# Decoder layer with spectral attention: one block for both halves, alternating banks at the end, a regrouped setup and a new order

## The chip, the core and the metric

The kernel runs on one core of a Trainium2 chip. Its five engines (TensorE or PE for matmuls, with its weight loads shown as PEld; VectorE or DVE; ScalarE or ACT; GpSimd or POOL; SyncE or SP, which here issues every DMA) each run their own stream of instructions and wait for each other through semaphores. The metric is the device time of one execution in microseconds (us), as the median of several runs.

## The reference

The input is 32 batches of 256 tokens of width 256, with a context of the same shape. Three residual parts follow each other, each behind a layer norm:

```python
def unit_projection(x):
    f = jnp.fft.fft(x)
    f = f / (jnp.abs(f) + EPS)
    return jnp.fft.ifft(f).real
...
    query = unit_projection(jnp.einsum('bsd,ed->bse', x, Wq) + bq)
    ...                                    # keys and values likewise
    s = jnp.cumsum(bind(keys, values), axis=1)
    out = unbind(s, query)                 # bind and unbind: products of spectra
...
    x = x + attn(layernorm(x))
    # cross attention: 16 heads of width 16, Vp = (K Wk + bk) Wv + bv,
    # O = layernorm(Q + softmax(Q K^T / 4) V), O = layernorm(O + gelu(O Wo + bo))
    x = x + xattn(layernorm(x), ctx)
    # feed forward: xr, xk mix a token with the one before it,
    # sigmoid(xr W_r) * (relu(xk W_k)^2 W_v)
    x = x + ffn(layernorm(x))
```

(Lines that begin with # stand for code of the reference that is left out; `layernorm` is the row-wise norm without weights.)

## The kernel before

Only one batch is worked on by each piece of code at a time, but many pieces are in flight: `attention` is a software pipeline over the batches. Each engine has a function `step(st)`, a list written out by hand of pieces with an offset: `exp_scores(st, 7, 5)` in step t works on batch t − 5. The steps run from −2 to 36; those from 7 to 27 are a hardware loop, the ones ahead of it fill the pipeline, the ones behind it drain it. The order of work on an engine is the order of that list; what else holds a piece back is the semaphores that it waits for.

Of a batch, the first part (spectra) goes: layer norm (`x_moments`, POOL's `inv_std`, `normalise`), transpose `turn_h`, the split of the transposed rows into a high and a low part (`h_high` on ACT, L757; `h_low` on DVE, L1005), spectra (`spec_0`, `spec_1`, `spec_q`), their copies and squares on ACT (`spectrum_out`, `square`), their magnitudes, the products (`kv_mult`, `g_mult`), a cumulative sum over tokens and the inverse. The second part goes: projections to q and k, which POOL and SP send through DRAM into the layout by heads (`q_low` at L1223 writes `q_parts`, `store_q` writes them to DRAM, `stack_q` at L357 loads `q_stack`); scores in two passes over 8 pairs of heads, one (`max_scores`, L633) into the two banks `n_pair` for the row maxima, which DVE takes (L1025), one (`exp_scores`, L650) into `t_pair` for the exponentials, which ACT takes (`exps`, L734); the products with the values (`attend`, L668) in two halves; ACT copies the result (`oT`, L765), PE turns it (`turn_o0`, `turn_o1`, L586), DVE divides (`take_heads`, L1036 and L1040), and POOL adds the query (`add_heads`, L1295).

Ahead of the steps stands a setup: PE multiplies the weights by the Fourier matrix (L713, into `psum[0..2]`) and the biases by it (L719, from `abw`, which DVE makes at L1183); DVE adds both (`transform`, L1147 and L1149); ACT and DVE split the sum `wf` in a high and a low part. POOL meanwhile writes rows of ones into `k_stack` (L1324), which the exponent pass needs.

Behind the steps stand a barrier of all engines, the clearing of the semaphores and a second barrier (L1330 to L1332). Then `feed_forward` runs as a block of its own on tiles of its own, also a pipeline with `step(st)`, offsets −1 to 4 over the same 32 batches: its first work is to load `o` (L1406) and the weights, to load ACT's table for gelu (L1554), and to normalise (`f_on`, L1504), turn (`f_onT`, L1545) and multiply by `f_wo` (L1455 the bias, L1440 the product).

## Time and profile before

| | |
|---|---|
| median of 3 runs (lowest to highest) | 1222.59 us (1222.08 to 1222.78) |
| the profiled execution | 1222.45 us, of which the span of its instructions is 1220.1 us |
| granted TensorE clock, mean over the span | 0.954 |
| PE busy | 1118.5 us (92%), 8868 matmuls |
| DVE busy | 1030.2 us (84%) |
| ACT busy | 907.2 us (74%) |
| POOL busy | 583.6 us (48%) |

An engine's busy share is a mean over the whole span; the attention ends near 918 us and the feed forward begins near 923 us, and what bounds a stretch is read in that stretch.

### The profile page before, as it was taken

To read this page: it belongs to the slowest core of one execution; us is meant where nothing else is said; L and a number is where in the kernel's file an instruction comes from. 1 tells how busy PE (TensorE), PEld (TensorE's weight loads), DVE (VectorE), ACT (ScalarE), POOL (GpSimd) and SP (SyncE) were. 2 spreads that over 40 slices of the span, in tenths; PEclk is the share of its full clock that TensorE was granted. 3 is DMA by queue.
4 is the path that set the end of the run, shared out by engine and by line. 5 is a ranking of instruction groups with operands and counts; after the bars stand their busy time and mean duration, and the time that the engine had idled before them with its cause. 6 is when DMAs were issued, how large, how long until landed. Compare 5 with 4: busy or idle time off the path is not lost. (4 is left out here: it accounts for less than half of the span.)

```text
span 1220.1 us, 27874 instructions
## 1 busy us (share of the span) xinstructions
PE 1118.5 (92%) x8868; PEld 886.8 (73%) x8868; DVE 1030.2 (84%) x2333; ACT 907.2 (74%) x1479; POOL 583.6 (48%) x974
## 2 busy tenths in 40 slices
PE   4578999999999999999999999988773999999997
PEld 3466777777777777777777777775432788888886
DVE  6668999999999999999999999996502898898985
ACT  1555788988888888888888888885442676776764
POOL 4354445544455445554455445552102556565562
PEclk8878999999999999999999999998866999999999
DMA  4055677557765677657775677655303222323221
GB/s 128 18 130 116 148 161 171 134 135 160 158 164 126 150 158 164 143 127 161 157 173 125 143 158 161 149 119 138 69 12 121 70 87 94 103 78 103 91 82 44
DMA packets 135738, 150.42 MB, mean 123 GB/s; under 512 B 10112, under 2 KB 115072, under 8 KB 135680
## 3 DMA queue, kind: packets, MB, share of 16 engines
q1 hardware_dynamic: 135680, 149.70, 51.2%
q8 instruction: 30, 0.49, 0.2%
q14 instruction: 28, 0.23, 0.1%
HBM read 89.37 MB, written 60.29 MB: 123 GB/s over the span
## 5 line engine op out<-in xcount | busy, mean ns | idle before, releaser
L1025 DVE TENSOR_REDUCE neg_max<-n_pair 128x4 f32<-128x1024 f32 x256 | 311.8, 1218 | 34.0 <-PE n_pair L633 33.8
L734 ACT ACTIVATE probs<-t_pair 128x1024 f32<-128x1024 f32 x256 | 263.0, 1027 | 92.6 <-PE t_pair L650 73.0
L633 PE MATMUL n_pair<-k_stack,q_stack 48*128 48x256 f32 x1024 | 127.1, 326 | 17.1 <-DVE neg_max L1025 13.9
L650 PE MATMUL t_pair<-q_stack,k_stack 51*128 51x256 f32 x1024 | 122.9, 319 | 13.6 <-ACT probs L734 8.7
L668 PE MATMUL bank<-probs,v_sb 128*32 128x256 f32 x2048 | 134.1, 406 | 0.0
L633 PEld LDWEIGHTS n_pair<-k_stack,q_stack 48*128 48x128 f32 x1024 | 78.4, 187 | 59.4 <-issue 24.0
L1295 POOL TENSOR_TENSOR o_sb<-q_rows,heads 128x256 f32<-128x256 f32 x64 | 46.8, 732 | 143.9 <-DVE heads L1040 143.8
L565 PE MATMUL bank<-wf,hT 128*128 128x512 f32 x384 | 111.4, 429 | 4.4 <-DVE hT L1005 2.6
L650 PEld LDWEIGHTS t_pair<-q_stack,k_stack 51*128 51x128 f32 x1024 | 80.0, 192 | 48.1 <-issue 24.3
L1203 POOL TENSOR_TENSOR var_eps<-moments,eps_sb 128x2 f32<-128x2 f32 x64 | 14.4, 226 | 179.0 <-DVE moments L960 179.0
L668 PEld LDWEIGHTS bank<-probs,v_sb 128*32 128x32 f32 x2048 | 60.9, 115 | 49.8 <-issue 9.7
L565 PEld LDWEIGHTS bank<-wf,hT 128*128 128x128 f32 x384 | 72.0, 201 | 26.0 <-DVE hT L1005 8.7
L1671 POOL TENSOR_TENSOR f_rstd<-f_var_eps,half_neg 128x2 f32<-128x2 f32 x96 | 76.5, 797 | 4.5
L1223 POOL TENSOR_TENSOR q_parts<-qT,q_parts 128x512 fp32r<-128x512 f32 x32 | 41.4, 1292 | 70.7 <-ACT q_parts L739 70.7
L1479 PE MATMUL bank<-f_xk,f_wk 128*128 128x256 f32 x256 | 60.7, 380 | 4.3 <-DVE f_xk L1585 4.3
L1683 POOL TENSOR_TENSOR f_diff<-f_hT 128x512 f32<-128x512 f32 x32 | 33.3, 1041 | 65.1 <-ACT f_hT L1515 65.1
L1440 PE MATMUL n_pair<-f_wo,f_onT 128*128 128x256 f32 x256 | 63.6, 393 | 0.0
L1440 PE MATMUL bank<-f_wv,f_k 128*128 128x256 f32 x256 | 60.6, 380 | 0.0
L1440 PE MATMUL bank<-f_wr,f_xr 128*128 128x256 f32 x256 | 60.5, 379 | 0.0
L525 PE MATMUL bank<-idft_sb,gT 128*128 128x256 f32 x384 | 54.9, 294 | 3.9 <-DVE gT L996 3.9
L1664 POOL TENSOR_TENSOR f_var_eps<-f_moments,eps_sb 128x2 f32<-128x2 f32 x96 | 31.1, 323 | 56.1 <-DVE f_moments L1576 56.1
L525 PE MATMUL bank<-wv_sb,k_parts 128*128 128x256 f32 x384 | 57.8, 301 | 0.0
(167 smaller groups left out, 2953.3 us busy)
## 6 DMA issues: line engine op xcount, KB each, us to landing
k_scratch<-k_parts SPq DMA_DIRECT2D x32, 512.0 KB, 2.8
q_scratch<-q_parts SPq DMA_DIRECT2D x32, 512.0 KB, 3.3
k_stack<-k_scratch SPq DMA_DIRECT2D x64, 256.0 KB, 5.3
q_stack<-q_scratch SPq DMA_DIRECT2D x64, 256.0 KB, 6.5
x_sb<-in_x SPq DMA_DIRECT2D x32, 256.0 KB, 6.4
cT<-in_ctx SPq DMA_DIRECT2D x32, 256.0 KB, 7.0
k_stack<-k_scratch SPq DMA_DIRECT2D x64, 128.0 KB, 4.1
q_stack<-q_scratch SPq DMA_DIRECT2D x64, 128.0 KB, 7.1
```

The source lines that it names most:

```text
L525: last = pe.matmul(bank[:, s * D:(s + 1) * D], left[:, part, c, s * P:(s + 1) * P], right[:, other, c], start=(start and s + c + part + ot ...
L565: last = pe.matmul(bank[:], hT[:, part, c, first:first + P], w.wf[:, other, c, 0:2].rearrange("p i n -> p (i n)"), start=(c + part + other ...
L633: last = pe.matmul(n_pair[:, 512 * c + s * S:512 * c + (s + 1) * S], q_stack[rows, r, j, s * P:(s + 1) * P], k_stack[rows, r, j], start=Tr ...
L650: last = pe.matmul(t_pair[:, 512 * c + s * S:512 * c + (s + 1) * S], k_stack[rows, r, j, s * P:(s + 1) * P], q_stack[rows, r, j], start=Tr ...
L668: last = pe.matmul(pv_bank[32 * j:32 * j + 32, (g % 2) * S:(g % 2 + 1) * S], v_sb[:, st.slot(off), s, h], probs[:, h % 8, s], start=(s == ...
L734: act.activation(probs[:, 2 * (j % 4):2 * (j % 4) + 2].rearrange("p h s n -> p (h s n)"), t_pair[:], ACT.Exp, scale=SOFTMAX_SCALE).then_in ...
L1025: v.tensor_reduce(neg_max[:, st.slot(off), :, 2 * j:2 * j + 2].rearrange("p s c -> p c s"), n_pair[:].rearrange("p (c s n) -> p c s n", c= ...
L1223: pool.tensor_tensor(q_parts[:, LO], qT[:], q_parts[:, HI], ALU.subtract).then_inc(q_lo, 1)
L1295: pool.tensor_tensor(o_sb[:, :, cols], q_rows[:, r, :, cols], heads[:, half].rearrange("p s h d -> p s (h d)"), ALU.add) \
L1440: last = pe.matmul(bank[:, s * D:(s + 1) * D], left[:, c, s * P:(s + 1) * P], right[:, c], start=(first and s == 0 and c == 0), stop=(c == ...
L1479: last = pe.matmul(k_bank[:, m * S:(m + 1) * S], wk[:, c, m * P:(m + 1) * P], xk[:, c], start=(m == 0 and c == 0), stop=(c == DC - 1), ski ...
L1671: pool.tensor_tensor(rstd[:, n], var_eps[:, n], w.half_neg[:], ALU.pow).then_inc(rstd_done[n], 1)
```

## The change

The change has four parts.

1. `feed_forward` no longer has a block, tiles or semaphores of its own. It returns five functions, one for each engine, which the attention's block calls. Its tiles are views of tiles that the attention uses early in a batch (`old`: `x_sb`, `sq`, `probs`, `spec` and others), its semaphores are the attention's and count on from there (`base=B`), and barrier and clearing are gone. A part of it called the head is placed inside the attention's last steps: SP loads three batches and the weights in step B + 3, DVE and POOL make the statistics of the first batch in step B + 4, ACT loads the table and normalises that batch behind the last batch's last exponentials, PE turns it behind the last `attend`. The rest starts behind the last `turn_o1`, once `heads_done` of the last batch is set.
2. For the last batch, `exp_scores` of odd pairs write into `n_pair` instead of `t_pair`; each waits for the exponentials two pairs back instead of one.
3. In the setup the ones are written by ACT (two ACTIVATE from `one`) instead of POOL; 48 matmuls of zeros stand ahead of PE's first; DVE normalises the first batch ahead of `transform`, the casts come first in it and `h_low` of the first batch comes inside it; `wf` is split in three pieces; the bias products go to other banks; `biases()` moves into `h_low` of batch 1.
4. The steps of the loop have a new order on every engine, as the diff shows.

In the diff, `in_turn` is true for the last batch, and `tiles_free` waits until the last batch's `o_set`, `q_lo`, `x1b_done` and store of x1 are done. Lines that are only indented anew are left out.

```diff
@@ Step: counts of semaphores that go on from the attention @@
-    def __init__(self, t, i=None, batches=B):
+    def __init__(self, t, i=None, batches=B, base=0):
...
+        return self.base + (min(n, self.batches) if self.i is None else R * self.i + n)
...
@@ SyncE @@
             def step(st):
-                store_x1(st, 2)
+                if st.i is None and st.t == B + 3:
+                    tiles_free(sp)
+                    ffn.sync(sp, head=True)
                 load_x(st, -2)
                 store_o(st, 5)
+                store_x1(st, 2)
                 store_k(st, 1)
                 store_m(st, 3)
                 stack_m(st, 3)
-                store_q(st, 1)
                 stack_k(st, 1)
+                store_q(st, 1)
                 stack_q(st, 1)
                 load_c(st, -1)
@@ TensorE @@
-                if j > 0 or st.past(off):
+                if j > 0 and in_turn(st, j, off):
+                    pe.wait_ge(max_done[-1], B)
+                    if j > 1:
+                        pe.wait_ge(exp_done[j - 2], B)
+                elif j > 0 or st.past(off):
                     pe.wait_ge(exp_done[j - 1], st.after(off, int(j == 0)))
+                pair = n_pair if in_turn(st, j, off) and j % 2 else t_pair
...
+                if half == 1 and st.i is None and st.t - off == B - 1:
+                    pe.wait_ge(o_set, B)
+                    pe.wait_ge(v_done, B)
+                    pe.wait_ge(mT_done, B)
+                    ffn.tensor(pe, head=True)
...
             def step(st):
-                max_scores(st, 3, 3)
                 exp_scores(st, 7, 5)
+                max_scores(st, 3, 3)
...
-                max_scores(st, 5, 3)
                 exp_scores(st, 2, 4)
+                max_scores(st, 5, 3)
...
+            pe.wait_ge(zeros_set, 1)
+            for _ in range(SPARE):
+                pe.matmul(psum[3][:, 0:P], max_parts[:, 0], max_parts[:, 1], start=True, stop=True)
             pe.wait_ge(first_in, 16 * FIRST_LOADS)
...
             run_steps(pe, step, FIRST_STEP, LOOP_FIRST, LOOP_STEPS, END_STEP)
+            pe.wait_ge(heads_done[0], B)
+            pe.wait_ge(heads_done[1], B)
+            ffn.tensor(pe, head=False)
@@ ScalarE @@
+                if j == PAIRS - 1 and st.i is None and st.t - off == B - 1:
+                    tiles_free(act)
+                    ffn.scalar(act, head=True)
...
             def step(st):
+                spectrum_out(st, 1, 0)
+                square(st, 1, 0)
                 exps(st, 7, 5)
-                spectrum_out(st, 2, 0)
-                square(st, 2, 0)
                 turned_hi(st, 1, "turn_g", gT, "inverse", gT_hi)
+                square(st, 2, 0)
                 exps(st, 0, 4)
-                exps(st, 1, 4)
                 values_out(st, 1, 5)
+                spectrum_out(st, 2, 0)
                 log_squares(st, 0)
+                exps(st, 1, 4)
                 magnitudes(st, 0)
+                v_out(st, 2)
                 exps(st, 2, 4)
                 log_magnitudes(st, 0)
-                v_out(st, 2)
...
-                q_high(st, 1)
                 exps(st, 6, 4)
-                spectrum_out(st, 1, -1)
-                square(st, 1, -1)
+                q_high(st, 1)
...
-            act.wait_ge(setup_v, WF_DONE - 3)
-            act.activation(w.wf[:, HI], wf_raw, ACT.Copy).then_inc(setup_a, 1)
+            act.wait_ge(setup_g, 6)
+            for c in range(DC):
+                rows = side(c, 32, 32)
+                act.activation(k_stack[rows].rearrange("p r h n -> p (r h n)"),
+                               w.one[rows].to_broadcast([32, R * HP * S]), ACT.Copy).then_inc(ones_set, 1)
+            h_high(Step(-1), -1, first=True)
+            for i in range(3):
+                act.wait_ge(setup_v, 10 + 3 + 1 + i)
+                act.activation(w.wf[:, HI, :, i], wf_raw[:, :, i], ACT.Copy).then_inc(setup_a, 1)
@@ VectorE @@
+                if st.i is None and st.batch(off) == 1:
+                    biases()
...
             def step(st):
+                if st.i is None and st.t == B + 4:
+                    tiles_free(v)
+                    ffn.vector(v, head=True)
+                x_moments(st, -1)
                 maxima(st, 1, 3)
                 g_mult(st, 1)
                 maxima(st, 2, 3)
-                x_moments(st, -1)
...
                 maxima(st, 4, 3)
+                kv_sums(st, 0)
                 residual(st, 1)
                 x1_moments(st, 1)
-                kv_sums(st, 0)
...
             def transform():
+                chain(v.tensor_copy(w.ident_bf[:], w.ident[:]))
+                chain(v.tensor_copy(w.tri[:], tri_sb))
                 for i in range(3):
-                    v.wait_ge(setup_mm, 4 + i)
-                    chain(v.tensor_copy(shift[:, i], psum[3 + i][:, 0:D]))
+                    v.wait_ge(setup_mm, 4 if i == 0 else 6)
+                    chain(v.tensor_copy(shift[:, i], added[i]))
...
-                chain(v.tensor_copy(w.ident_bf[:], w.ident[:]))
-                chain(v.tensor_copy(w.tri[:], tri_sb))
-                v.wait_ge(setup_a, 1)
-                chain(v.tensor_tensor(w.wf[:, LO], wf_raw, w.wf[:, HI], ALU.subtract))
+                h_low(Step(-1), -1, first=True)
+                for i in range(3):
+                    v.wait_ge(setup_a, 1 + i)
+                    chain(v.tensor_tensor(w.wf[:, LO, :, i], wf_raw[:, :, i], w.wf[:, HI, :, i], ALU.subtract))
...
             first_moments()
+            normalise(Step(-1), -1, 0, x_sb[:, 0], h_sb, "turn_h", h_done, first=True)
...
             step(Step(0))
-            biases()
@@ GpSimd @@
             def step(st):
-                add_heads(st, 0, 5)
+                if st.i is None and st.t == B + 4:
+                    tiles_free(pool)
+                    ffn.gpsimd(pool, head=True)
+                c_low(st, 1)
                 inv_std(st, -1, 0)
+                add_heads(st, 0, 5)
+                q_low(st, 2)
...
-                c_low(st, 0)
-                q_low(st, 1)
...
-            for c in range(DC):
-                pool.memset(k_stack[side(c, 32, 32)].rearrange("p r h n -> p (r h n)").bitcast(F32), 1.0) \
-                    .then_inc(ones_set, 1)
-                pool.wait_ge(ones_set, c + 1)
+            pool.wait_ge(zeros_set, 1)
             run_steps(pool, step, FIRST_STEP, LOOP_FIRST, LOOP_STEPS, END_STEP)
+            ffn.gpsimd(pool, head=False)
...
-    nc.all_engine_barrier()
-    nc.clear_and_free_semaphores(sems)
-    nc.all_engine_barrier()
@@ feed_forward: its tiles, semaphores and banks @@
-def feed_forward(nc, w, psum, x1_dram, o_dram, wo, wr_t, wk_t, wv_t, out):
+def feed_forward(nc, w, psum, old, x1_dram, o_dram, wo, wr_t, wk_t, wv_t, out):
...
+    o = old.x_sb
+    x1b = ring(old.sq[:].rearrange("p s i n -> p (s i n)"))
+    late = old.probs[:].rearrange("p h s n -> p (h s n)")
+    x2, y = (ring(late[:, i * R * ST * D:(i + 1) * R * ST * D]) for i in range(2))
...
+        if head:
+            for b in range(R):
+                sp.wait_ge(old.o_out[b], 16)
+                sp.dma_start(o[:, b], rows_of(o_dram, b)).then_inc(o_in[b], 16)
...
+        if head:
+            pe.wait_ge(on_done, B + 1)
+            turn(on_bank, on, on_turned)
+            return
...
+        if head:
             nc.scalar.preload_act_table_set("gelu_and_others")
+            normalise(Step(0, base=B), 0, 0, o[:, 0], on, on_done)
+            return
```

What the order of instructions shows of it at three places follows. Each row is line, operation, output, inputs and shape, and in brackets the semaphores waited for; line numbers of rows after are those of the changed kernel.

VectorE's setup, from the products of the biases (`probs` holds `wf_raw` and `shift`) to the first `h_low` (`hT`). Before:

```order
L1147 COPY probs<-bank 128x256 [waits setup_mm,w_in]
L1147 COPY probs<-n_pair 128x256 [waits setup_mm,setup_v] x2
L1149 SCALAR_TENSOR_TENSOR probs<-probs,bank 128x2x256 [waits setup_v] x3
L1152 CAST idb_sb<-id_sb 128x128 [waits setup_v]
L1153 CAST tri_r<-sq 128x256 [waits setup_v]
L1155 TENSOR_TENSOR wf<-probs,wf 128x1536 [waits setup_a,setup_v]
L986 TENSOR_SCALAR h_sb<-x_sb,moments,rstd 128x256 [waits rstd_done0,setup_v]
L986 TENSOR_SCALAR h_sb<-x_sb,moments,rstd 128x256
L1005 SCALAR_TENSOR_TENSOR hT<-bank,hT 128x512 [waits hT_hi]
```

After:

```order
L1054 TENSOR_SCALAR h_sb<-x_sb,moments,rstd 128x256 [waits rstd_done0]
L1054 TENSOR_SCALAR h_sb<-x_sb,moments,rstd 128x256
L1218 CAST idb_sb<-id_sb 128x128 [waits w_in]
L1219 CAST tri_r<-sq 128x256 [waits setup_v]
L1222 COPY probs<-bank 128x256 [waits setup_mm,setup_v]
L1222 COPY probs<-t_pair 128x256 [waits setup_mm,setup_v] x2
L1224 SCALAR_TENSOR_TENSOR probs<-probs,n_pair 128x2x256 [waits setup_v] x2
L1224 SCALAR_TENSOR_TENSOR probs<-probs,t_pair 128x2x256 [waits setup_v]
L1075 SCALAR_TENSOR_TENSOR hT<-bank,hT 128x512 [waits hT_hi,setup_v]
L1230 TENSOR_TENSOR wf<-probs,wf 128x2x256 [waits setup_a]
L1230 TENSOR_TENSOR wf<-probs,wf 128x2x256 [waits setup_a,setup_v] x2
```

The normalisation of the first batch (`h_sb`) and the casts went from behind the sum to ahead of it, `h_low` went from the end to ahead of the split of `wf`, and that split became three pieces.

GpSimd in a steady step of the loop, about the step's start (`o_sb` is `add_heads`, `q_parts` is `q_low`, `var_eps` and `rstd` are `inv_std` of the next batch). Before:

```order
L1283 TENSOR_TENSOR x1b<-x,vec 128x512 [waits x1_done,x1_out2]
L1244 TENSOR_TENSOR c_parts<-cT,c_parts 128x512 [waits c_hi]
L1223 TENSOR_TENSOR q_parts<-qT,q_parts 128x512 [waits q_hi,qT_done,q_out2]
L1295 TENSOR_TENSOR o_sb<-q_rows,heads 128x2x128 [waits heads_done0,o_set]
L1203 TENSOR_TENSOR var_eps<-moments,eps_sb 128x2 [waits moments_done0,rstd_done0]
L1207 TENSOR_TENSOR rstd<-var_eps,half_neg 128x2 [waits var_done0,h_done]
```

After:

```order
L1359 TENSOR_TENSOR x1b<-x,vec 128x512 [waits x1_done,x1_out2]
L1320 TENSOR_TENSOR c_parts<-cT,c_parts 128x512 [waits c_hi]
L1279 TENSOR_TENSOR var_eps<-moments,eps_sb 128x2 [waits moments_done0,rstd_done0]
L1283 TENSOR_TENSOR rstd<-var_eps,half_neg 128x2 [waits var_done0,h_done]
L1371 TENSOR_TENSOR o_sb<-q_rows,heads 128x2x128 [waits heads_done0,o_set]
L1299 TENSOR_TENSOR q_parts<-qT,q_parts 128x512 [waits q_hi,qT_done,q_out2]
```

`q_low` now stands behind the first `add_heads`, which waits for `heads_done0`, and behind `inv_std`; before, it stood ahead of both.

ScalarE from the last batch's last exponentials on (`probs` are exponentials, `oT` the copy of the last half; `f_on` and `kv_cross` are the same tile of the feed forward under its two names). Before, with the feed forward's brackets naming reused semaphore numbers:

```order
L734 ACTIVATE probs<-t_pair 128x1024 [waits t_scores5,pv_done0]
L734 ACTIVATE probs<-t_pair 128x1024 [waits t_scores6,pv_done1]
L734 ACTIVATE probs<-t_pair 128x1024 [waits t_scores7,pv_done1]
L765 ACTIVATE oT<-bank 128x512 [waits pv_done3,pe_turn_o1]
L195 UNCONDITIONAL_BRANCH
L1495 UNCONDITIONAL_BRANCH [waits barrier_Pool_Activation_PE_DVE_SP_release]
L1554 ACT_TABLE_LOAD
L1504 ACTIVATE f_on<-f_o,f_shift,f_rstd 128x256 [waits m_out2,x_in1]
```

After:

```order
L791 ACTIVATE probs<-n_pair 128x1024 [waits t_scores5,pv_done0]
L791 ACTIVATE probs<-t_pair 128x1024 [waits t_scores6,pv_done1]
L791 ACTIVATE probs<-n_pair 128x1024 [waits t_scores7,pv_done1]
L1616 ACT_TABLE_LOAD [waits x1b_done,x1_out1,q_lo,o_set]
L1566 ACTIVATE kv_cross<-x_sb,kv_odd 128x256 [waits sq_done0]
L1566 ACTIVATE kv_cross<-x_sb,kv_odd 128x256
L825 ACTIVATE oT<-bank 128x512 [waits pv_done3,pe_turn_o1]
```

The table load and the first normalisation went from behind the barrier to ahead of the last `oT`, and the odd pairs' exponentials read `n_pair`.

## Rows read from the trace of the kernel before

**Rows 1.** Busy time by engine over 122 us of steady loop (window, its length, us busy and instructions, granted clock).

```profile
244.00:366.00 122.00, 121.02 (x1136) 94.00 (x1134) 115.60 (x227) 107.16 (x171) 60.83 (x93) 1.00 0.68 154
```

**Rows 2.** The setup instruction of line L1183 on VectorE (least, median, largest ns).

```profile
L1183 DVE TENSOR_SCALAR probs<-sq,oT x6: 285/286/4345, 9.3 to 15.0; 128x128 f32<-128x128 f32 x6
```

**Rows 3.** The timeline of the setup (start us, duration us, engine, line, operation, [idle before]).

```profile
3.11 10.48 POOL L1324 MEMSET k_stack<- 32x6144 f32 x2
16.58 0.42 DVE L1147 COPY probs<-bank 128x256 f32<-128x256 f32 x1 [0.21 <-PE bank L719]
16.79 0.70 POOL L1207 TENSOR_TENSOR rstd<-var_eps,half_neg 128x2 f32<-128x2 f32 x1
18.76 2.13 DVE L1149 SCALAR_TENSOR_TENSOR probs<-probs,bank 128x512 f32<-128x512 f32 x3
21.19 0.29 DVE L1153 CAST tri_r<-sq 128x256 fp32r<-128x256 f32 x1
24.31 0.73 DVE L986 TENSOR_SCALAR h_sb<-x_sb,moments,rstd 128x256 f32<-128x256 f32 x2
27.03 0.69 DVE L1005 SCALAR_TENSOR_TENSOR hT<-bank,hT 128x512 fp32r<-128x512 f32 x1 [1.99 <-ACT hT L757]
27.87 4.75 PE L565 MATMUL bank<-wf,hT 128*128 128x512 f32 x12 [1.59 <-DVE hT L1005]
```

**Rows 4.** Groups of matmuls by line in two windows of the setup (busy us, mean ns).

```profile
L713 PE MATMUL bank<-sq,spec 128*128 128x256 f32 x12 | 5.5, 647 | 5.6 <-DMA sq<-in_tri 5.6
L719 PE MATMUL n_pair<-sq,probs 128*128 128x256 f32 x8 | 1.9, 379 | 0.0
```

**Rows 5.** The timeline of the fill (first steps).

```profile
43.27 0.69 DVE L1005 SCALAR_TENSOR_TENSOR hT<-bank,hT 128x512 fp32r<-128x512 f32 x1 [5.65 <-ACT hT L757]
74.01 0.59 ACT L836 ACTIVATE sq<-bank 128x512 f32<-128x512 f32 x1
75.19 0.69 DVE L996 TENSOR_TENSOR gT<-bank,gT 128x512 fp32r<-128x512 f32 x1 [0.79 <-ACT gT L749]
```

**Rows 6.** The timeline of ScalarE, the same instruction in two steady steps.

```profile
292.24 0.37 ACT L855 ACTIVATE mT<-bank 48x256 fp32r<-48x256 bf16 x1
317.26 0.37 ACT L855 ACTIVATE mT<-bank 48x256 fp32r<-48x256 bf16 x1
```

**Rows 7.** The timeline of GpSimd and VectorE about one step start of the loop.

```profile
321.74 1.28 POOL L1223 TENSOR_TENSOR q_parts<-qT,q_parts 128x512 fp32r<-128x512 f32 x1 [1.95 <-ACT q_parts L739]
325.84 0.74 POOL L1295 TENSOR_TENSOR o_sb<-q_rows,heads 128x256 f32<-128x256 f32 x1 [2.82 <-DVE heads L1040]
327.32 0.94 DVE L1075 SCALAR_TENSOR_TENSOR mag<-sq 128x762 f32<-128x762 f32 x1
```

**Rows 8.** The timeline of TensorE, first max scores of a batch.

```profile
314.07 0.50 PE L633 MATMUL n_pair<-k_stack,q_stack 48*128 48x256 f32 x4
```

**Rows 9.** The loads of q_stack between 297 and 315 us, by tile.

```profile
L357 SPq DMA_DIRECT2D q_stack<-q_scratch x4: 539/603/609, 301.4 to 303.3; - x4
DMA to landing us min/median/max: 5.7/6.8/7.2
```

**Rows 10.** The page's DMA issues, the store ahead of those loads.

```profile
q_scratch<-q_parts SPq DMA_DIRECT2D x32, 512.0 KB, 3.3
```

**Rows 11.** The timeline of TensorE at the end of the attention.

```profile
907.10 0.50 PE L650 MATMUL t_pair<-q_stack,k_stack 51*128 51x256 f32 x4 [1.17 <-ACT probs L734]
911.43 3.64 PE L668 MATMUL bank<-probs,v_sb 128*32 128x256 f32 x32
```

**Rows 12.** The timeline between the attention and the feed forward.

```profile
917.04 0.42 DVE L1040 TENSOR_TENSOR heads<-bank,den 128x256 f32<-128x256 f32 x1
923.42 1.28 ACT L1554 ACT_TABLE_LOAD   x1 [7.63 <-PEq L1332]
928.84 1.09 ACT L1504 ACTIVATE f_on<-f_o,f_shift,f_rstd 128x256 f32<-128x256 f32 x2 [4.13 <-POOL f_shift L1675]
932.21 0.61 PE L1455 MATMUL n_pair<-bias_rows,picks_sb 128*128 128x512 bf16 x1 [1.11 <-ACT f_onT L1545]
```

737 lines of the change are left out of this document (377 added, 360 removed).

## The prediction

> **What bounds the kernel now.** I read the busy time of each engine in a stretch of steady loop first, then the timelines of the places that the change touches: setup, fill, the ends of steps, the end of the attention and the gap behind it.
>
> In the loop TensorE is busy 121.02 of 122.0 us [rows 1], so there the step is PE's own work: one ScalarE instruction comes again after 317.26 − 292.24 = 25.02 us [rows 6], and with 21 steps in the loop and some more at full depth ahead of and behind it this is about 27 steps. VectorE comes next with 115.60 of 122.0. A change of order can take at most about 1 us in 122 from this stretch, but it can add to it without bound, as soon as PE waits for something.
>
> Outside the loop PE waits much, and what counts is the chain that ends last. In the setup it is VectorE's: its instruction L1183 takes 0.286 us five times and 4.345 us once [rows 2], just while GpSimd writes ones into `k_stack`, in two memsets that end at 13.59 [rows 3]. VectorE's work runs from there in one chain (copies, sums, casts, split of `wf`, normalisation, `h_low`) to the first spectra on PE at 27.87 [rows 3]. In the last batch PE waits for ScalarE's exponentials before it may write `t_pair` again, 1.17 us ahead of one pair [rows 11]. From the end of the last `attend` at 911.43 + 3.64 = 915.07 [rows 11] to the first matmul with `f_wo`'s bank at 932.21 [rows 12] nothing of any weight runs on PE: 17.14 us.
>
> **The change part by part.** The sum is made against the profiled execution, 1222.45 us (span 1220.1 and 2.35 outside it), 0.14 below the median.
>
> *Setup, −6.5 us.* Without the memsets, L1183 loses 4.345 − 0.286 = 4.06 us, and its last one ends at 15.29 − 4.06 = 11.2 instead of 15.29 [rows 2]. From there, by the same instructions' durations: the statistics and GpSimd's `rstd` took from 15.29 to 17.49 [rows 3], so 2.2, which gives 13.4; the normalisation 0.73 and a tenth of waiting, 14.3; two casts of up to 0.29, 14.8; three copies of 0.42, 16.1; three sums 2.13, 18.2; `h_low` 0.69, 18.9; the three pieces of the split of `wf`, each of 512 elements as `h_low` is, 3 × 0.69, 21.0 [rows 3]. The first spectra follow 0.15 us later, as now (27.72 to 27.87): 21.15, a gain of 6.7.
>
> This wants the bias products done by about 14.8. PE makes the twelve of them behind 24 others, whose first twelve take 647 ns each where later ones of that shape take 379 [rows 4]. If the 48 added matmuls of zeros, which run while PE waits for its first loads, change nothing in this, the 24 end at 13.8 as now and the twelve near 16.5; two copies then come after that, and the spectra start at about 22.5, a gain of 5.4. If they make the first twelve as short as the later ones, 12 × 0.27 = 3 us come free, more than is wanted, and the spectra themselves (4.75 us for twelve, twelve times 0.4 [rows 3]) may also run shorter. I take 6.5, nearer to the first; bounds 5.3 and 8.
>
> ScalarE's two instructions for the ones have no row like them; by 0.59 us for 512 elements [rows 5], 6144 elements take at most 7.1 each, 14.2 for both, from 2.1 to 16.3. The high part of `hT`, queued behind them, is not wanted before VectorE is at `h_low` at 18.2, so they cost nothing up to about 17; the first load of `k_stack`, which waits for them, is steps away.
>
> *Fill, −3 us.* Steps in the fill are shorter than 25 us and bound by chains through ScalarE. There a square of 0.59 us stands ahead of the copy of `gT`, for which VectorE then waits 0.79 [rows 5]; the new order takes that square (or a copy like it) out of the chain in each of some five steps: 5 × 0.59 = 3. `biases()` goes into a place where VectorE idles 5.65 us ahead of an `h_low` [rows 5]. Bounds: 0, if another chain ends just behind, and −6, if the squares of both pieces count.
>
> *Loop, 0 us.* PE's work is the same and is all of the step. What can lengthen it is a wait, and one edit cuts into a slack: `q_low`. It started at 321.74 and took 1.28; now it stands behind `add_heads`, which ends at 325.84 + 0.74 = 326.58 [rows 7] as heads come no sooner. It ends near 327.9. Queued behind it are the store (3.3 us [rows 10]), so 331.2, and four loads that SP issues from there over 1.9 us (301.4 to 303.3 [rows 9]), the last at 333.1. A load lands after 5.7 to 7.2 us [rows 9]: the last between 338.8 and 340.3. PE wants them for the first max scores at 314.07 + 25.02 = 339.09 [rows 6, 8]. Before, the last landed at 303.3 + 7.2 = 310.5, 3.6 us ahead of 314.07. So the slack goes from 3.6 to something between +0.3 and −1.2. I take +0.3, no cost, since the short landing is that of the load with the least ahead of it, and `k_stack`'s loads now stand ahead of the store, so that they are out of the way. At the middle of the two ends, 0.4 late, it would cost 27 × 0.4 = 10 us. `c_low` and `inv_std` ahead of `add_heads` fall into 2.82 us of idle time [rows 7]. The loop could also gain what little PE idles, 1 in 122: 3 us at most with the reordered first pieces.
>
> *Drain, −3 us.* The eight exponentials of the last batch are chained: PE writes `t_pair`, ScalarE reads, PE waits. With two banks in turn such waits of 1.17 [rows 11] fall away, three of them ahead of pairs that nothing else holds up: 3.5, from which the new order of the last steps (exponentials ahead of max scores) takes some half back, since nothing is left to fill them with. Bounds 0 (then 1199 in all) and −5. Taking `n_pair` costs nothing: the last batch's maxima, for which the first odd pair waits, are over a step earlier.
>
> *Seam, −14.2 us.* The 17.14 us hold the last heads, their store, two barriers, clearing, loads, table load, statistics, normalisation and turn. What stays on the path is only that PE's rest of the feed forward waits for the last heads, which end at 917.04 + 0.42 = 917.46 [rows 12], 2.4 after the last `attend`. PE's turn of the first normalised batch stands ahead of `turn_o1` and may hold it 0.4; with a tenth for the semaphore, 2.9 us. 17.14 − 2.9 = 14.2. The table load (1.28) and the normalisation (1.09) [rows 12] stand ahead of ScalarE's last `oT` now: 2.37 us, hidden as long as the last `attend` still has work for that long behind the last exponential. It has 3.64 / 2 = 1.8 for the last two pairs [rows 11], so up to 0.6 may show. If both lay wholly behind it, the seam would be worth 12; if PE lost nothing at all, 17. SP's loads, in step B + 3, wait for `tiles_free`; behind that wait stand the stores of the last heads, whose data come later anyway. In its steady part the feed forward issues the same work.
>
> Sum: −6.5 − 3 + 0 − 3 − 14.2 = −26.7; 1222.45 − 26.7 = 1195.75, so **1196 us**.
>
> **A rule weighed.** The long L1183 (4.345 us) lies under GpSimd's second memset and ends as that ends [rows 2, 3]. The Trainium skill, page "SBUF — State Buffer", section "SBUF: two separate sides", says why: VectorE and GpSimd share one pair of ports, an exclusive lock held for a whole instruction, whose loser blocks entirely; VectorE takes it in its two-port mode, or with two SBUF inputs against a GpSimd instruction that reads SBUF. The trace agrees for the setup. By the second case the moved `q_low` speaks against the change, by what rival C works out.
>
> **The rivals.**
>
> *A: setup and fill gain nothing.* Other chains (weights that load late, the fill's own latencies) could hand the 9.5 us back before the loop. For it: the fill is a chain of many engines. Against it: 4 us of pure blocking stand at its very start [rows 2]. Time: 1222.45 − 17.2 = 1205.
>
> *B, on the other side: `q_stack` becomes the bound of the loop.* If the last load lands late by 1.0 us or more, past 340.1, 27 steps cost 27 us and the gain is gone; at the long end, 340.3, they cost 32: 1228, slower. For it: the largest landing of this tile is 7.2 [rows 9]. Against it: the transfers that made it so go earlier now. Between the two ends it gives 1196 to 1222.
>
> *C: `q_low` blocks VectorE.* At 326.6 to 327.9 it overlaps `squares_added`, 0.94 us at 327.32 [rows 7], both with two inputs in SBUF. VectorE would lose up to 0.75 a step where it has (122.0 − 115.60) / 4.9 = 1.3 us of room [rows 1]. If none of that room can be used: 27 × 0.75 = 20, so 1216.
>
> **How the numbers follow.** Forecast 0.72; A 0.10 (1205); B 0.13, of it 0.06 at up to 1206, 0.02 up to the time before and 0.05 slower; C 0.05, of it 0.02 within 0.2%. About 0.2% (2.4 us) can be told from no change. Faster: 0.72 + 0.10 + 0.08 + 0.03 = 0.93; same 0.02; slower 0.05. The range is 1189 to 1206: the lower end has the seam at 17, setup at 8 and the drain a little above its middle; the upper end is A, or B at 0.4 late. The long ends of B and of C stay outside, with some 0.1, and as much for more gain than 1189.
>
> **What would show it.** Setup: L1183 has no long instance, and the first spectra start at 21 to 22.5. Fill: the first steps are shorter by half a microsecond each. Loop: the same ScalarE instruction repeats after 25.0 us, and PE has no wait for a DMA of `q_stack` ahead of the first max scores. Drain: the last exponentials follow each other at about 1.1 us. Seam: the last `attend` ends some 3 us ahead of the first `f_wo` matmul, and no barrier lies between. The prediction is wrong if PE waits for `q_stack` in each step, or if VectorE's `squares_added` or its neighbours get longer by tenths.

## The result

The changed kernel takes 1181.44 us in the median of 4 runs (1176.69 to 1186.02), against 1222.68 in the median of 4 runs before: a ratio of 0.9664, 95% interval 0.9616 to 0.9711. One of the four runs before took 2100.34 us, far from the other three (1222.08 to 1222.78), and the ratio is that of the others. The gain is 41 us where 27 were forecast, and the time lies below the range of 1189 to 1206. The profiled execution took 1181.41 us (span 1179.6).

The windows view cuts both spans at the same events: the first spectra on TensorE, those of the seventh batch, those of the 29th, the last batch's first exponential, the end of the last `attend`, the first matmul into the bank of `f_wo`. Columns: window, its length, TensorE busy (matmuls), granted clock, DMA share, GB/s. Before:

```profile
0.00:27.87 27.87, 12.12 (x41) 0.88 0.45 140
27.87:166.43 138.56, 109.96 (x738) 0.85 0.49 110
166.43:717.81 551.38, 546.72 (x5082) 1.00 0.67 151
717.81:895.60 177.79, 157.39 (x1452) 0.92 0.54 119
895.60:915.07 19.47, 15.67 (x116) 0.59 0.04 13
915.07:932.21 17.14, 1.74 (x9) 0.60 0.47 155
932.21:1220.14 287.93, 274.89 (x1436) 0.99 0.26 83
```

After:

```profile
0.00:21.41 21.41, 13.54 (x88) 0.93 0.57 183
21.41:152.63 131.22, 104.17 (x738) 0.89 0.46 117
152.63:699.28 546.65, 544.79 (x5082) 1.00 0.61 152
699.28:876.04 176.76, 157.22 (x1452) 0.92 0.50 126
876.04:888.41 12.37, 10.27 (x116) 0.90 0.47 156
888.41:891.94 3.53, 1.11 (x9) 1.00 0.00 0
891.94:1179.62 287.68, 274.68 (x1436) 0.99 0.27 83
```

Line by line: setup −6.46 (forecast −6.5), fill −7.34 (−3), 22 loop steps −4.73 (0), the steps behind them −1.03, drain −7.10 (−3), seam −13.61 (−14.2), feed forward −0.25: together −40.5. Setup and seam came near what was forecast. Fill, loop and drain each gave some 4 to 5 us more. In fill and drain the granted clock is higher too, and TensorE's busy time falls with it at the same count of matmuls.

The setup after, by the timeline, and the instruction that answers to [rows 2]:

```profile
L1258 DVE TENSOR_SCALAR probs<-sq,oT x6: 286/287/288, 9.6 to 11.2; 128x128 f32<-128x128 f32 x6
2.05 10.66 ACT L1000 ACTIVATE k_stack<-one 32x6144 fp32r<-32x6144 f32 x2
13.80 0.74 DVE L1054 TENSOR_SCALAR h_sb<-x_sb,moments,rstd 128x256 f32<-128x256 f32 x2 [1.19 <-POOL rstd L1283]
18.57 0.69 DVE L1075 SCALAR_TENSOR_TENSOR hT<-bank,hT 128x512 fp32r<-128x512 f32 x1
21.41 1.19 PE L604 MATMUL bank<-wf,hT 128*128 128x512 f32 x2 [6.10 <-DVE wf L1230]
```

No instance is long any more, ScalarE writes the ones until 12.7, and VectorE's chain runs as in the sum (`h_low` at 18.6, spectra at 21.4; [rows 3] had 27.03 and 27.87).

The drain and the seam after, by the timeline:

```profile
885.33 1.04 ACT L791 ACTIVATE probs<-t_pair 128x1024 f32<-128x1024 f32 x1
886.23 1.06 ACT L791 ACTIVATE probs<-n_pair 128x1024 f32<-128x1024 f32 x1
887.31 1.28 ACT L1616 ACT_TABLE_LOAD   x1
887.34 1.07 PE L714 MATMUL bank<-probs,v_sb 128*32 128x256 f32 x16 [0.24 <-ACT probs L791]
888.60 1.09 ACT L1566 ACTIVATE kv_cross<-x_sb,kv_odd 128x256 f32<-128x256 f32 x2
891.41 0.42 DVE L1110 TENSOR_TENSOR heads<-bank,den 128x256 f32<-128x256 f32 x1
891.94 0.38 PE L1515 MATMUL n_pair<-bias_rows,picks_sb 128*128 128x512 bf16 x1 [0.99 <-DVE heads L1110]
```

The last three exponentials follow each other at 0.9 us without a wait. The last 16 matmuls of `attend` take 1.07 us; 32 took 3.64 before [rows 11]. Table load and normalisation reach 1.3 us past the last `attend`, so the seam is 3.53 and not 2.9. No run takes the seam apart: that barrier, clearing, loads and table load are what fell away there is read from the timelines.

The place that I feared most, `q_stack` in a steady step (timeline of GpSimd, the loads by tile, timeline of TensorE):

```profile
286.17 1.29 POOL L1299 TENSOR_TENSOR q_parts<-qT,q_parts 128x512 fp32r<-128x512 f32 x1
L390 SPq DMA_DIRECT2D q_stack<-q_scratch x4: 544/601/603, 290.9 to 292.8; - x4
DMA to landing us min/median/max: 3.7/4.6/5.2
298.98 0.50 PE L674 MATMUL n_pair<-k_stack,q_stack 48*128 48x256 f32 x4
```

`q_low` starts late, right behind `add_heads`, as the order shows. The last load is issued at 292.8 and lands at 298.0 at the latest, 1.0 us ahead of its matmul. A landing takes 3.7 to 5.2 us, not 5.7 to 7.2 [rows 9]. That `k_stack`'s loads are out of the way fits this: with ScalarE's, GpSimd's or three other lists put back the loads of both stacks still land within 5.5 us in the loop (8.2 at most before). SyncE's own old order was put back in no run.

### The profile page after: what moved, and what is told of

The parts are those of the page before. It is cut to its first block and busy times, and to the rows that moved or that the text cites. A ratio compares the mean times of both kernels' runs of the same rounds, so it can differ in the third digit from the quotient of the medians.

```text
span 1179.6 us, 27998 instructions
## 1 busy us (share of the span) xinstructions
PE 1105.8 (94%) x8916; PEld 881.4 (75%) x8916; DVE 1013.4 (86%) x2335; ACT 917.5 (78%) x1483; POOL 569.8 (48%) x972
## 5 line engine op out<-in xcount | busy, mean ns | idle before, releaser
L791 ACT ACTIVATE probs<-t_pair 128x1024 f32<-128x1024 f32 x252 | 259.5, 1030 | 38.6 <-PE bank L714 20.8
L696 PE MATMUL t_pair<-q_stack,k_stack 51*128 51x256 f32 x1008 | 125.6, 328 | 14.4 <-ACT probs L791 8.8
L674 PE MATMUL n_pair<-k_stack,q_stack 48*128 48x256 f32 x1024 | 121.1, 314 | 10.6 <-DVE neg_max L1095 9.6
L1738 POOL TENSOR_TENSOR kv_odd<-kv_odd,half_neg 128x2 f32<-128x2 f32 x96 | 76.5, 797 | 4.5
L1750 POOL TENSOR_TENSOR g_sb<-inv 128x512 f32<-128x512 f32 x32 | 33.3, 1040 | 65.2 <-ACT inv L1577 65.2
L1539 PE MATMUL bank<-h,spec 128*128 128x256 f32 x256 | 60.7, 380 | 4.3 <-DVE h L1648 4.3
L1500 PE MATMUL n_pair<-spec,kv 128*128 128x256 f32 x256 | 63.5, 393 | 0.0
L1500 PE MATMUL bank<-mag,qT 128*128 128x256 f32 x256 | 60.6, 380 | 0.0
L1500 PE MATMUL bank<-spec,h_sb 128*128 128x256 f32 x256 | 60.5, 379 | 0.0
L1539 PEld LDWEIGHTS bank<-h,spec 128*128 128x128 f32 x256 | 48.4, 190 | 11.7 <-issue 5.2
L1500 PEld LDWEIGHTS n_pair<-spec,kv 128*128 128x128 f32 x256 | 50.6, 198 | 7.0
```

What stands on the lines that cost most here:

```text
L674: last = pe.matmul(n_pair[:, 512 * c + s * S:512 * c + (s + 1) * S], q_stack[rows, r, j, s * P:(s + 1) * P], k_stack[rows, r, j], start=Tr ...
L696: last = pe.matmul(pair[:, 512 * c + s * S:512 * c + (s + 1) * S], k_stack[rows, r, j, s * P:(s + 1) * P], q_stack[rows, r, j], start=True ...
L791: act.activation(probs[:, 2 * (j % 4):2 * (j % 4) + 2].rearrange("p h s n -> p (h s n)"), pair[:], ACT.Exp, scale=SOFTMAX_SCALE).then_inc( ...
L1500: last = pe.matmul(bank[:, s * D:(s + 1) * D], left[:, c, s * P:(s + 1) * P], right[:, c], start=(first and s == 0 and c == 0), stop=(c == ...
L1539: last = pe.matmul(k_bank[:, m * S:(m + 1) * S], wk[:, c, m * P:(m + 1) * P], xk[:, c], start=(m == 0 and c == 0), stop=(c == DC - 1), ski ...
L1738: pool.tensor_tensor(rstd[:, n], var_eps[:, n], w.half_neg[:], ALU.pow).then_inc(rstd_done[n], 1)
```

## The experiments

Each is compared with the kernel before, run beside it. Stretches are those of the windows above. The time of one and the same program scatters by 3 to 10 us here, so a stretch of the profile often tells more than the median.

**The drain: banks alone, and all but the banks.** The first puts the alternation into the kernel before, the second takes it out of the changed one, by this edit of `in_turn`:

```diff
-            return st.i is None and st.t - off == B - 1
+            return False
```

> The kernel before, with one part of the change alone: the last batch's odd exponent scores go to the other pair of banks. In the changed kernel the stretch from the last batch's first exponential to the end of its last attend went from 19.47 to 12.37 us, where I had allowed 3 us. Theory 1 (the banks do it, and the matmuls of the last attend run at the higher clock because TensorE no longer pauses): the stretch is 12 to 14 us here too, the granted clock in it about 0.9 instead of 0.59, the time 1215 to 1217. Rival (the banks save only the waits, as I had priced them, and the rest comes from the new order of the last steps): the stretch is 15.5 to 17 us, the clock stays near 0.6, the time 1219 to 1220.

> The changed kernel with the last batch's exponent scores all in one pair of banks, as before. With the banks alone the kernel before lost 6.1 us in the stretch from the last batch's first exponential to the end of its last attend (19.47 to 13.35), with the clock higher. If banks and clock are all of the drain's gain, this one has 18 to 20 us there and a time 5 to 7 us above the changed kernel's. If the new order of the last steps carries a share of its own, it has 15 to 17 and 2 to 4.

Measured: 1215.6 us, ratio 0.9943 (0.9926 to 0.9960), for the banks alone; 1188.3 us, 0.9706 (0.9672 to 0.9740), without them. The drain's window of each, and below them that of a run with the banks in which three engines' lists were put back (see the fill):

```profile
894.81:908.16 13.35, 10.28 (x116) 0.89 0.06 21
879.66:898.32 18.66, 14.38 (x116) 0.68 0.28 93
881.41:898.09 16.68, 14.11 (x116) 0.60 0.32 109
```

The banks are 6.1 of the 7.1 us, and the same 116 matmuls are busy for 10.28 instead of 15.67 us. The first run came as theory 1 had it, the second within the 18 to 20 us that it should have if banks and clock are all of the gain. What the banks are worth goes with the clock, and that does not always come up. In two profiles with them, the changed kernel's among these, the drain takes 12.37 us at 0.90, in twelve 13.35 to 13.61 at 0.76 to 0.89, and in the third row here 16.68 at 0.60. So at the low clock the banks save 2.8 us, by this one profile; the rest is the clock.

**The setup: ones by GpSimd again, and no spare matmuls.**

```diff
-SPARE = 48
+SPARE = 0
```

> The changed kernel with the ones written by GpSimd in two memsets of 5.2 us instead of by ScalarE. If these block VectorE's products for the bias (4.35 us for one instead of 0.29), as before, that instruction is long again and the first spectra start 3 to 4.1 us later than 21.41, at 24.5 to 25.5; the time rises by as much, up to 2 us more or less by the clock of the fill. If another chain was just behind, they start at 22 to 23.

> The changed kernel without the 48 spare matmuls at its start. In the changed kernel the first spectra start at 21.41 us. Theory 1 (the spare matmuls bring TensorE to its higher clock before the weights arrive): the first twelve products of the weights take about 650 ns again instead of 380, the bias products end 1 to 2 us later, and the first spectra start at 22.3 to 23. Rival (VectorE's chain sets it anyway): they start at 21.4 to 21.6. Either way the time moves by under 2 us, unless the fill behind it meets another clock.

With GpSimd's memsets (put back as in the diff of the change): 1187.3 us, 0.9700 (0.9668 to 0.9732). By the instruction view, then the setup's window:

```profile
L1254 DVE TENSOR_SCALAR probs<-sq,oT x6: 285/286/4604, 9.1 to 15.0; 128x128 f32<-128x128 f32 x6
0.00:25.13 25.13, 14.44 (x88) 0.91 0.49 156
```

One product is long again, and the spectra start 3.7 us later: so much of the 6.5 is the memsets; the other 2.7, the regrouped chain, was not tried apart. The Trainium skill, page "SBUF — State Buffer", section "SBUF: two separate sides", has VectorE and GpSimd share a pair of ports as an exclusive lock; this run agrees, 4604 ns under the memset and 287 without it.

Without the spare matmuls: 1183.9 us, 0.9676 (0.9652 to 0.9700), spectra at 21.37. They gain 0.4 us at most: VectorE's chain began 0.4 us earlier in this run and lost that again in a wait of 0.40 for the bias products, since the first seven of TensorE's products took some 634 ns again instead of 379. With all of them at 379 the changed kernel still gained only 6.5, so the bound of 8, which rested on them, was not in reach.

**The loop: one order after the other put back.** GpSimd's, VectorE's, TensorE's, then both of the last (each list as in the diff of the change, read backwards).

> The changed kernel with GpSimd's steps in the order of before (add_heads first, c_low and q_low last). The steady step is 24.85 us in the changed kernel and 25.06 before. Theory 1 (GpSimd's c_low lay under VectorE's second product of g_mult, which took 1.52 us before and takes 0.41 now, and TensorE waited on VectorE behind it): the product takes about 1.5 us again, the step is 25.0 to 25.1, and the time rises by 4 to 6 us. Rival (TensorE's own order, exponent scores ahead of max scores at two places, saves 0.2 us a step): the product is long again but the step stays at 24.85, and the time does not move.

> The changed kernel with VectorE's steps in the order of before (x_moments behind the second maxima, kv_sums behind x1_moments). GpSimd's old order left the step at 24.85 us and the second product of g_mult at 0.41, so neither came from there. Theory 1 (x_moments ahead of g_mult moves that product away from the GpSimd instruction that it collided with, and TensorE's turn_h2, which waits for VectorE, comes sooner): the product takes 1.5 us again, the step is 25.0 to 25.1, the time 4 to 6 us above the changed kernel's. Rival (TensorE's order): the step stays at 24.85.

> The changed kernel with TensorE's steps in the order of before (max scores 3 ahead of exponent scores 7, max scores 5 ahead of exponent scores 2). Theory 1 (VectorE's order): the step stays at 24.85 us, g_mult's second product at 0.41. Rival (TensorE's order saves 0.2 us a step): the step is 25.0 to 25.1 and the time 4 to 6 us above the changed kernel's. The last steps ahead of the last batch may be up to 1 us longer by either.

> The changed kernel with both VectorE's and TensorE's steps in the order of before. With one of the two put back the mean step stayed at 24.86 to 24.90 us, so neither alone is the cause. Theory (TensorE waits at turn_h2 for VectorE's normalisation; either edit is enough to end that wait): with both back the step is 25.0 to 25.1 us, the time 5 to 9 us above the changed kernel's, some of it in the fill. Rival (ScalarE's or GpSimd's order counts too, or they must come together): the step stays under 24.95.

| put back | us (ratio, interval) | 22 loop steps | one step |
|---|---|---|---|
| none | 1181.4 (0.9664, 0.9616 to 0.9711) | 546.65 | 24.85 |
| GpSimd | 1184.5 (0.9685, 0.9658 to 0.9712) | 546.59 | 24.85 |
| VectorE | 1187.9 (0.9719, 0.9686 to 0.9752) | 547.70 | 24.90 |
| TensorE | 1183.0 (0.9677, 0.9643 to 0.9710) | 546.94 | 24.86 |
| VectorE and TensorE | 1185.2 (0.9701, 0.9675 to 0.9726) | 547.98 | 24.91 |

The first theory on GpSimd fell: its old order leaves the step at 24.85, and the product of `g_mult` at 0.41, which its rival did not expect either. VectorE's 24.90 lies between its theory and its rival; TensorE's run came as the theory there had it. The theory on VectorE and TensorE together fell as well: with both back the step is 24.91 and not 25.06. VectorE's order does decide how long the second product of `g_mult` takes (by the instruction view, before, after, and after with VectorE's old order):

```profile
L1097 DVE TENSOR_TENSOR g_odd<-sums,unit_q x32: 410/1516/1522, 49.2 to 820.6; 128x254 f32<-128x254 f32 x32
L1167 DVE TENSOR_TENSOR g_odd<-sums,unit_q x32: 408/410/1505, 40.2 to 801.1; 128x254 f32<-128x254 f32 x32
L1167 DVE TENSOR_TENSOR g_odd<-sums,unit_q x32: 409/1511/1519, 39.2 to 808.0; 128x254 f32<-128x254 f32 x32
```

But with 1.1 us less in it on VectorE, VectorE's whole new order gives TensorE 0.05.

**The fill: ScalarE's order, then the clock held up.** The first run puts ScalarE's list back. The others add matmuls that nothing reads where TensorE waits in steps −1 to 3, as here; the same went into the kernel before, with 110 ahead of the first turn.

```diff
                 piece(st, "turn_g")
+                spare(st, (1, 2, 3), 16)
...
                 piece(st, "turn_h")
+                spare(st, (0,), 80)
+                spare(st, (1, 2, 3), 12)
```

> The changed kernel with ScalarE's steps in the order of before. From the first spectra on to those of the seventh batch it is 131.2 us in the changed kernel and 138.6 before; I had allowed 3 us for this order. Theory 1 (the squares in ScalarE's chain of each filling step): the steps of the fill are 0.5 to 0.6 longer each, 134 to 135 in all, at a like clock. Rival (the clock: in the third step TensorE's granted clock is 0.96 instead of 0.78, and that step is 4.0 us shorter, all the others 0.2 to 1.4): if the order of ScalarE decides whether TensorE pauses long enough to lose its clock, that step alone is some 4 us longer here; if it does not, the fill stays at 131 to 132. The steady step should stay at 24.85 by both, up to 0.1.

> The changed kernel with spare matmuls in places where TensorE waits in the setup and the filling steps (90 ahead of the first spectra, 124 in step 0, 42 to 98 in steps 1 to 3). In the changed kernel TensorE's granted clock is low in some 27 us between the first spectra and those of the seventh batch, 38 in the kernel before. Theory 1 (the clock sets much of the fill): the low time falls under 10 us, and the 131.2 us fall to 122 to 127; the time is 4 to 9 us below the changed kernel's 1181. Rival (chains of latencies set it, a faster TensorE just waits longer): the low time falls but the stretch stays at 129 to 132.

> The kernel before with the same spare matmuls in its filling steps (110 ahead of the first turn). Its stretch from the first spectra to those of the seventh batch is 138.6 us, 7.35 more than in the changed kernel. Theory 1 (most of that difference is the clock): with the clock up in both, the stretch here is within 3.5 us of the one of the changed kernel with spare matmuls. Rival (it is the order of ScalarE and VectorE and the late work on the biases): the difference stays at 5 to 8 us. The first spectra should start 1 us earlier at most, and the time falls by what the stretch loses.

ScalarE's old order: 1187.6 us, 0.9705 (0.9666 to 0.9745), fill 133.40 (between its theory and its rival), step 24.83. The changed kernel with spare matmuls: 1172.1 us, 0.9594 (0.9565 to 0.9623). The kernel before with them: 1225.8, 1.0004 (0.9988 to 1.0019). Fill of each:

```profile
21.42:145.01 123.59, 111.64 (x1045) 1.00 0.48 123
35.99:169.14 133.15, 114.86 (x1044) 0.97 0.51 115
```

In the changed kernel theory 1 came true. The clock is worth 7.6 us in the changed kernel's fill and 5.4 in that of before, one profile each. In the kernel before the setup gave it back: the spare matmuls stood in front of the first turn, and the spectra start at 35.99, 8.1 us later, where 1 us earlier at most had been expected. With the clock at or near its upper level (2.4 GHz) in both, 9.56 us stay between the two kernels, more than either theory had. So most of the shorter fill is not the clock's, as I had come to think; the clock blurred it. Four more runs hold it up and put one thing back at a time:

> The changed kernel with spare matmuls in setup and fill, and the steps of ScalarE, VectorE and TensorE in the order of before; GpSimd keeps the new one. With the clock up, the stretch from the first spectra to those of the seventh batch is 123.6 us with the new orders and 133.2 in the kernel before. Theory 1 (these three orders are the 9.6 us): 131 to 134 us. Rival (the late work on the biases, or the setup, is half of it or more): under 128.5. The steady step: 25.0 to 25.1 if ScalarE's order is what ended the last of the waits, 24.85 to 24.92, as without it, if GpSimd's did.

> The changed kernel with spare matmuls in setup and fill and VectorE's steps in the order of before. Without spare matmuls this order put back made the fill 6.4 us longer (131.2 to 137.7), but TensorE's clock was low in 9 us more of it. If the order itself lengthens the chain, the fill is 127 to 131 us here, at a high clock, instead of 123.6. If that was the clock alone, it is 123.5 to 125.

> The changed kernel with spare matmuls in setup and fill and ScalarE's steps in the order of before. I had given this order 3 us of the fill, five times a square of 0.59; without spare matmuls it measured 2.2 (131.2 to 133.4) at a like share of low clock. If the pricing holds, the fill is 126 to 127.5 us here instead of 123.6; if the clock blurred it, 124 to 125.5 or over 128.

> The changed kernel with spare matmuls in setup and fill and VectorE's work on the biases (4.9 us) behind step 0 again instead of ahead of the second batch's h_low. I had put this at nothing beyond the 3 us of the fill. If the work stands in the chain of step 1, the fill is 126 to 128.5 us instead of 123.6, all of it in the second or third step; if VectorE has room for it there, it is 123.5 to 124.5.

| put back, clock held up | us (ratio, interval) | fill | against 123.59 |
|---|---|---|---|
| ScalarE | 1176.5 (0.9617, 0.9601 to 0.9633) | 125.94 | +2.35 |
| VectorE | 1178.1 (0.9635, 0.9619 to 0.9651) | 127.58 | +3.99 |
| place of the biases | 1176.2 (0.9621, 0.9605 to 0.9637) | 126.80 | +3.21 |
| ScalarE, VectorE, TensorE | 1186.1 (0.9696, 0.9679 to 0.9712) | 129.14 | +5.55 |

Each row is one profile, and the fill of one program scatters even so: with the same spare matmuls in it, it took 125.19 and 123.26 us in the two last runs below. The single steps, from one batch's first spectra to the next, say more. The place of the biases is all in the second (19.94 instead of 16.75 us). ScalarE's order is 0.5 us in each of the first three, though its fill of 125.94 lies just under the 126 to 127.5 of its pricing. VectorE's order is 0.6 us in the second step and 1.7 in the third, where its clock was 0.92.

That the first three rows add up to 9.55 of the 9.56 us is luck. With all three orders back the fill is 129.14, neither the 131 to 134 of the theory nor the rival's under 128.5, and the sum does not hold step by step: the third takes 24.97 us in the kernel before with spare matmuls, at a clock of 0.89, and 22.12 in this run, at 0.92. What these 2.9 us are (the clock, or the orders of GpSimd and SyncE) is open.

What VectorE's order does, by its timeline in the third step, with the new order and then with the old one:

```profile
62.29 0.41 DVE L1153 TENSOR_TENSOR kv<-kv,kv_odd 128x254 f32<-128x254 f32 x1
63.33 0.69 DVE L1176 TENSOR_TENSOR x<-x_sb,bank 128x512 f32<-128x512 f32 x1 [0.30 <-PE bank L562]
```

```profile
64.08 0.69 DVE L1176 TENSOR_TENSOR x<-x_sb,bank 128x512 f32<-128x512 f32 x1 [0.96 <-PE bank L562]
65.84 0.39 DVE L1153 TENSOR_TENSOR kv<-kv,kv_odd 128x254 f32<-128x254 f32 x1
```

`kv_sums` (L1153) has its inputs, but in the old order it stands behind the residual (L1176), which waits for TensorE, and behind its statistics: it starts 3.6 us later, and with it the chain to the cumulative sum that needs it.

The run with three orders also settles the loop, by its window:

```profile
150.42:702.04 551.62, 546.74 (x5082) 1.00 0.60 151
```

That is 25.07 us a step, as before the change. So the 0.21 us a step come from these three orders. ScalarE's alone may be put back at no loss (24.83), VectorE's and TensorE's together at 0.06; with all three the wait is back. Whether VectorE's or TensorE's new order would be enough by itself was not tried.

Which wait it is, the timelines of ScalarE and TensorE show: before, with the three orders back, and after.

```profile
309.12 0.59 ACT L899 ACTIVATE v_sb<-bank 128x512 f32<-128x512 f32 x1
309.19 0.50 PE L633 MATMUL n_pair<-k_stack,q_stack 48*128 48x256 f32 x4
309.76 0.66 PE L510 MATMUL bank<-id_sb,h 128*128 128x128 f32 x4
```

```profile
293.23 0.59 ACT L979 ACTIVATE v_sb<-bank 128x512 f32<-128x512 f32 x1
293.87 0.66 PE L547 MATMUL bank<-id_sb,h 128*128 128x128 f32 x4
```

```profile
291.81 0.60 ACT L959 ACTIVATE v_sb<-bank 128x512 f32<-128x512 f32 x1 [0.53 <-PE bank L562]
294.32 0.50 PE L674 MATMUL n_pair<-k_stack,q_stack 48*128 48x256 f32 x4
294.75 0.66 PE L547 MATMUL bank<-id_sb,h 128*128 128x128 f32 x4
```

`turn_h2` (`bank<-id_sb,h`) writes the PSUM bank that `proj_v` used last, so `bank_free` has it wait for `v_out`, the instruction with which ScalarE reads that bank (`v_sb<-bank`). In the first two kernels it starts 0.05 us behind the end of `v_out`, in each of 20 steps. After the change `v_out` stands two places earlier in ScalarE's list and ends at 292.41, long before. With ScalarE's list alone put back it ends 0.16 us ahead of `turn_h2`, just in time. So the theory that `turn_h2` waits for VectorE's normalisation was wrong: it waited for ScalarE.

**The end of the attention, and a faster version.** Six spare matmuls take the place of each piece that has no batch any more in steps 32 to 35 (36 is the last one):

```diff
                 if not st.live(off):
+                    if st.i is None and B <= st.t <= B + 3:
+                        bank_free(st, name)
+                        for _ in range(6):
+                            pe.matmul(work[name][:, 0:P], w.ident_bf[:], w.ident_bf[:], start=True, stop=True)
                     return
```

> The changed kernel with 6 spare matmuls in place of each piece that has no batch any more in the last four steps of the attention. From the spectra of the 29th batch on to the last batch's first exponential it is 176.8 us, with the granted clock low in 27 of them. If the clock there sets the time, the low time falls under 12 us and the stretch to 170 to 174, and the time falls by 3 to 7 us. Rival (exponentials on ScalarE and transfers of the last maxima set these steps): it stays at 176 to 178, or grows by the spare matmuls' own time.

> The changed kernel with spare matmuls in setup and fill, and 6 in place of each piece that has no batch any more in steps 32 to 34 (not in the last one). The spare matmuls of the fill took the fill from 131.2 to 123.6 us; those of the end took the stretch ahead of the last batch's first exponential from 176.8 to 173.0, but the drain behind it from 12.4 to 14.8. If both come together and the drain is left alone, the time is 1166 to 1170 us (fill 123.6, last steps 173 to 175, drain 12.4 to 13.6). Rival (what the last steps gain, the drain loses to a lower clock): 1171 to 1174.

> The same with the spare matmuls of the end in steps 32 to 35, as in the run with the end alone. If the longer drain there came from the spare matmuls of the last step, this one is 1 to 2 us slower than the one without them; if it was chance of the clock, the two are equal within 1 us.

Alone: 1181.4 us, 0.9636 (0.9602 to 0.9670); the last steps took 173.02 instead of 176.76, the drain 14.76, and the fill, in which nothing was changed, 135.00 at a clock of 0.85. So the 3.7 us in the last steps did not show in the time, where 3 to 7 had been expected. With the spare matmuls of the fill and without those of step 35: 1169.0 us, 0.9548 (0.9528 to 0.9569); with them 1171.9, 0.9573 (0.9556 to 0.9589). The drain speaks for leaving step 35 alone (13.50 against 14.42 us, though the clock is higher with the spare matmuls, 0.97 against 0.77); the times do not settle it, since their intervals overlap. 1169 is 12 us below the changed kernel. Fill, last steps and drain of that version:

```profile
21.24:146.43 125.19, 113.49 (x1045) 0.99 0.49 122
693.11:868.04 174.93, 162.93 (x1614) 0.96 0.51 128
868.04:881.54 13.50, 11.68 (x116) 0.77 0.40 135
```

The 12 us are clear of the scatter (a ratio of 0.9548 against 0.9664). The 3.1 us between this version and the one with the spare matmuls of the fill alone (1172.1) are not: the two intervals touch. By the profiles the last steps took 173.0 to 176.9 us in the three runs with spare matmuls there and 175.8 to 180.2 in all others.

## Why the prediction was right in part

The time came out 14 us below the forecast, by three steps of the sum: fill, loop and drain. Each went beyond its own bound (−7.34 against −6, −4.73 against −3, −7.10 against −5). With all five terms at their bounds the sum would be 1183.5, still above what was measured. Nor does the range's lower end follow from what is named for it: seam at 17 and setup at 8 give 1191.5, and 1189 would need a drain of 5.5, beyond its bound.

*Setup, −6.5: right* (−6.46), by the chain that was added up and not by the clock that stood beside it. *Seam, −14.2: right* (−13.61); the table load showed up by the 0.6 us that were named as its most.

*Fill, −3: the step that failed by most.* It priced ScalarE's order alone, and that term held (2.35 at a steady clock, half a microsecond a step as its mechanism says). VectorE's order, which it did not cost, was worth 3.99 in one profile, part of it at a lower clock, and the biases, put "into a place where VectorE idles" at no gain, 3.21: the place that they left was in the chain of the second step. How these parts add up is open in the third step, as said above. They also shrank on the way. Of their six instructions the longest took 1.55 us before and 0.69 after, by the timelines:

```profile
44.33 1.55 DVE L1166 TENSOR_TENSOR probs<-heads,probs 128x512 f32<-128x512 f32 x1
```

```profile
31.10 0.69 DVE L1241 TENSOR_TENSOR probs<-heads,probs 128x512 f32<-128x512 f32 x1
```

Before, it ran beside a GpSimd product, after it had the time to itself; put back to its old place, it takes 1.56 us again. That the GpSimd product is the cause was not tried apart.

*Loop, 0: wrong by 4.7 us in 22 steps.* "PE's work is the same and is all of the step" took a busy share of 99% for work alone, and that step failed: TensorE waited for ScalarE's `v_out` in each step, as shown above. The matmuls themselves are as long as before (all 5082 added up one by one, 1669.1 and 1668.9 us). But their records overlap (0.50 us for the max scores above, and the next one starts 0.43 later), and a wait first takes that overlap away and only then shows as idle time. By the windows of the result TensorE's idle time in these steps fell from 4.66 us (551.38 − 546.72) to 1.86, and the time covered by matmuls by 1.93. By the starts of the matmuls, averaged over 20 steps, it is 0.57 us from the seventh pair's max scores to `turn_h2` before and 0.43 after, and 0.57 and 0.49 from the fifth exponent scores to the first max scores, which start 0.15 us behind VectorE's last maximum in both. The gain of 4.73 is more than all the idle time of before; the prediction had put "3 us at most" on it, where its own 1 in 122 is 4.4 in 22 steps.

Rival B did not come: the landing was put at 5.7 to 7.2, it measured 3.7 to 5.2. Of rival C the first half came true: `squares_added` went from 0.94 us [rows 7] to 1.31, as the moved `q_low` lies beside it; with GpSimd's old order it is 0.94 again. That is 0.37 more, not the 0.75 that the rival put there without a row for it. The second half did not come true: the step is 24.85 with either order, so VectorE had room. After, and with GpSimd's old order:

```profile
L1145 DVE SCALAR_TENSOR_TENSOR mag<-sq x32: 937/1308/1318, 28.4 to 784.6; 128x762 f32<-128x762 f32 x32
L1145 DVE SCALAR_TENSOR_TENSOR mag<-sq x32: 935/943/955, 28.8 to 786.4; 128x762 f32<-128x762 f32 x32
```

*Drain, −3: the waits were right in kind, and the clock, put at nothing, was most of it.* Three waits of 1.17 were counted and the rest of the stretch left at the low clock of before (0.59). TensorE's idle time fell by 1.7 us (3.80 to 2.10), its busy time by 5.4 (15.67 to 10.27), as the clock came up to 0.90: the two halves of the last `attend` went from 2 × 3.64 to 4 × 1.07 us, 3.0 that nothing in the sum stood for. Where the clock stayed at 0.60 the drain was 2.8 us shorter, near the 3 of the sum. The half microsecond that the new order was to take back cannot be seen.

Rival A (setup and fill gain nothing) is refuted by the windows.

## What to carry to other kernels

A share of 99% busy is no proof that an order cannot gain: compare matmuls from start to start, since their records overlap and a short wait hides in that overlap. And a wait for a bank is one for the engine that reads what stood in it: here a ScalarE copy of another piece held up a transpose whose own input had been there for 0.4 us. Where TensorE runs below its full clock, price the matmuls behind a removed wait at the other level too; in the drain here the removed waits were worth more than their length wherever the clock came up. And in a pipeline's fill, work that has its inputs but stands behind another piece's wait belongs into the sum, on each engine.
